# A vision tower, a two-way scan and a router on one core: the closing branch of every engine's loop is announced at the top of the body

**Profiler page.** How to read it: one execution, slowest core, us unless ns; L and a number is a source line. 1 busy time by engine, 2 the same in 40 slices (tenths; PEclk the granted TensorE clock), 3 DMA queues, 4 the chain that set the end, 5 groups by cost and what they waited for, 6 DMA issues and landing times. The chain is left out here.

```text
span 8181.2 us, 116060 instructions
## 1 busy us (share of the span) xinstructions
PE 6725.6 (82%) x33290; PEld 3782.0 (46%) x33290; DVE 6709.8 (82%) x8110; ACT 6220.4 (76%) x13680; POOL 829.6 (10%) x555
## 2 busy tenths in 40 slices
PE   7887877788888888888888888888888888888570
PEld 3444444444444544454444445444444444444240
DVE  2788888888888888888888888888888888888833
ACT  4877767688878887888788878888788878887434
POOL 0144342500000000000000000000000000000075
PEclk8998999999999999999999999999999999999775
DMA  2343333233333333333333333333333333333366
GB/s 98 113 143 122 136 112 116 101 124 136 119 133 124 131 126 133 126 126 131 127 126 124 130 125 126 124 132 123 126 124 136 119 133 126 127 128 123 133 122 203
DMA packets 282797, 1040.75 MB, mean 127 GB/s; under 512 B 37570, under 2 KB 129526, under 8 KB 273824
## 3 DMA queue, kind: packets, MB, share of 16 engines
q1 hardware_dynamic: 248352, 1014.00, 34.6%
q0 software_dynamic: 33792, 21.18, 1.6%
HBM read 955.77 MB, written 90.98 MB: 128 GB/s over the span
## 5 line engine op out<-in xcount | busy, mean ns | idle before, releaser
L880 DVE TENSOR_TENSOR_SCAN hs<-dA,hs 128x1584 f32<-128x1584 f32 x512 | 1766.7, 3450 | 161.7 <-issue 152.8
L1080 PE MATMUL psS<-KM,Q 128*99 128x394 f32 x4096 | 1737.8, 528 | 71.2 <-ACT PTs L622 56.3
L616 ACT ACTIVATE P<-psS,least_s 99x197 f32<-99x197 f32 x4096 | 1469.6, 452 | 146.7 <-DVE least_s L819 138.2
L691 ACT ACTIVATE dA<-dt_,aneg 128x394 f32<-128x394 f32 x2048 | 1207.2, 631 | 164.4 <-DVE hs L880 153.7
L1087 PEld LDWEIGHTS psS<-cst,P 99*99 99x99 f32 x8192 | 945.3, 172 | 822.7 <-ACT P L616 601.7
L1087 PE MATMUL psS<-cst,P 99*99 99x99 f32 x8192 | 1053.7, 262 | 242.2 <-ACT P L616 239.0
L819 DVE TENSOR_REDUCE least_s<-psS 99x2 f32<-99x394 f32 x2048 | 1080.7, 559 | 181.3 <-PE psS L1080 163.6
L622 ACT ACTIVATE PTs<-psS 99x396 f32<-99x396 f32 x2048 | 1012.1, 525 | 276.3 <-PE psS L1087 251.0
L871 DVE TENSOR_TENSOR hs<-hs,u 128x1584 f32<-128x1584 f32 x512 | 921.1, 1799 | 69.2 <-DMA hs<-bc_scratch 69.2
L885 DVE TENSOR_TENSOR hs<-hs,cr 128x1584 f32<-128x1584 f32 x512 | 920.7, 1798 | 0.0
L1172 PE MATMUL psY<-hs,cst 128*128 128x396 f32 x2048 | 779.3, 509 | 123.2 <-DVE hs L889 123.2
(11 more groups left out here) (215 smaller groups left out, 9252.6 us busy)
## 6 DMA issues: line engine op xcount, KB each, us to landing
hs<-bc_scratch SPq DMA_DIRECT2D x512, 792.0 KB, 4.1
cr<-bc_scratch SPq DMA_DIRECT2D x512, 792.0 KB, 5.7
pat<-patches SPq DMA_DIRECT2D x64, 1176.0 KB, 6.9
more_scratch<-zeros SPq DMA_DIRECT2D x64, 197.0 KB, 5.2
rows_scratch<-hs SPq DMA_DIRECT2D x1, 12352.0 KB, 43.0
PTs<-more_scratch SPq DMA_DIRECT2D x24, 512.0 KB, 6.1
sum_scratch<-HW SPq DMA_DIRECT2D x64, 148.5 KB
hs<-rows_scratch SPq DMA_DIRECT2D x24, 386.0 KB, 3.4
```

The lines of the kernel that those rows point to most:

```text
L616: last = nc.scalar.activation(P[:, r, b, m, 0:T], psS[0:CT, 2 * r + b, m * T:(m + 1) * T], ACT.Exp, bias=least_s[:, r, b, m:m + 1], scale= ...
L691: last = nc.scalar.activation(shifted(dA[:, g % 2, k, :]), images(dt_[:, d, :]), ACT.Exp, scale=aneg[:, d, n:n + 1])
L880: nc.vector.tensor_tensor_scan(h, a, h, 0.0, ALU.mult, ALU.add).then_inc(scan_ready, 1)
L1080: mm(psS[0:CT, 2 * r + b, 0:2 * T].rearrange("p (e t) -> p e t", e=2), Q[:, r, b, q * CT:(q + 1) * CT], KM[:, r, h % 2 * 2:h % 2 * 2 + 2, ...
```

**Starting point.**

- median of 3 runs: 8180.4 us
- lowest, highest: 8171.39, 8187.01 us
- the profiled execution: 8183.0 us
- its span: 8181.2 us
- mean granted TensorE clock: 0.944
- TensorE busy (PE): 6725.6 us, 82%
- VectorE busy (DVE): 6709.8 us, 82%
- ScalarE busy (ACT): 6220.4 us, 76%
- GpSimd busy (POOL): 829.6 us, 10%

**Task.**

```python
x = patch_embed(images)                       # (128, 197, 128)
for l in range(2):                            # transformer blocks, 8 heads of 16
    q, k, v = split(rmsnorm(x, ln1) @ wqkv.T)
    x = x + softmax(q @ k.T / 4) @ v @ wo.T
    h2 = rmsnorm(x, ln2)
    x = x + (silu(h2 @ wg.T) * (h2 @ wu.T)) @ wd.T
h = rmsnorm(x, ln_f)
h = layernorm(h + mamba(h, f) + flip(mamba(flip(h), b)))     # 16 states, 4 taps
w, idx = gate(h)                              # 8 of 64 experts, CAP = 256 rows each
h = layernorm(h + experts(h, w, idx))
```

**Modification.**

```diff
             for p in range(LAGS + 1):
                 run(lambda lag: p - lag, p)
-            with eng.Fori(0, STEPS - peel - LAGS - 1) as n:
+            with nc.Fori(0, STEPS - peel - LAGS - 1, engines=[eng.engine], hint_back_edge=True) as n:
                 run(lambda lag: n + (LAGS + 1 - lag), None)
             for p in range(STEPS - peel, STEPS + LAGS):
                 run(lambda lag: p - lag, p)
```

**After the run.** The kernel now needs 2.6% less time.

| | before | after |
|---|---|---|
| median | 8178.4 us | 7967.92 us |
| lowest, highest | 8171.39, 8187.01 us | 7963.51, 7969.53 us |
| ratio, 95% interval | | 0.9741 [0.9724, 0.9758] |
| span of the profiled execution | 8181.2 us | 7961.7 us |
| TensorE, VectorE, ScalarE busy | 82%, 82%, 76% | 84%, 84%, 78% |

The kernel became 210.5 us faster, 3.6 us for each of the 59 times that a loop branches back. Busy times hardly moved (VectorE 6709.8 to 6716.5 us), so idle time went.

What follows compares the result with a forecast made beforehand. VectorE was taken as the limit of the steady body; 2.2 us from its gap and 1.7 us from ScalarE's, 3.9 us times 59, is 230 us, so 8180 less 230 gives 7950 us, range 7870 to 8110.

Steps and rivals of the forecast that it cites:

- both gaps count, in series: Closing branch of the loop: VectorE's and ScalarE's idle gaps both cost time, together 3.9 us a body, 230 us over 59.
- ScalarE's gap: Idle 2.60 us before L597, ScalarE's first operation; closing it was to give 1.7 us in each body.
- VectorE is the limit: Steady loop body of 116.8 us: VectorE works nearly back to back and loses time only in a few gaps.
- VectorE's gap: Idle 2.52 and 2.75 us before VectorE's first operation; closing it was to give 2.2 us in each body.
- a remainder: At each branch back, some 0.4 us of each gap was expected to remain despite the announcement.
- the cap: TensorE's L1118 waits 1.67 us for L810 and could start only that much earlier, limiting ScalarE's gain to 1.7 us.
- What was taken back: Part of the 230 us gain might be lost again to busy engines and late broadcast loads; no size given.
- busy engines and late broadcast loads: TensorE and ScalarE, busy 82% and 76%, and broadcast loads turning up later might take back part of the gain.
- The other side: Announcement lost or target brought in too early: gaps stay, 8200 us; slower by over 0.2% had chance 0.06.
- the price that I gave: If the announcement failed, refetched code was to cost another 0.3 us in each body, giving 8200 us.

**Why the prediction was right, and which terms were off.**

**The main cause.** At each of 59 branches back VectorE and ScalarE stood still for 2.6 us, before the first operation of their next body. Announced a whole body ahead, the branch costs about 0.1 us. The profile before had 152.8 us idle before VectorE's first operation and 157.6 us before ScalarE's, 59 times each, with no releaser; after, both are gone. With VectorE's and ScalarE's loops alone announced the kernel took 7963.07 us beside 8185.29, the whole gain; with only the loops of TensorE, SyncE and GpSimd announced it took 8182.89 us, none of it. With half of the branches back written out as plain code and nothing announced, 29 gaps were left on each engine and the kernel gained 108.2 us, about half. With all loops announced right ahead of the branch instead of at the top, the gaps stayed. So a branch back that is not announced early costs the gap; that the gap is the fetch of the code at the body's top is argued from what follows. The Trainium skill says in "Runtime: NRT & Kernel Launch", section "Instruction fetch mechanics", that a taken branch to a target outside the loaded pages "forces a DMA fetch of the target page before execution can continue". The trace agrees as far as it goes: VectorE's and ScalarE's loops came with 590 packets on the instruction queue q14, 5 for each engine and time around, and these vanished with the announcement. In every gap exactly one packet begins, on VectorE 0.5 us after the engine fell idle and on ScalarE 1.0 us. It takes about 0.4 us and ends 1.6 or 1.2 us before the engine starts again; what fills that rest the trace does not show.

**That both gaps count, in series: right.** I argued that VectorE limits the body, that its own gap is lost outright, and that ScalarE's gap reaches it through the wait of VectorE's L810 for ScalarE's L598, the operation right behind ScalarE's first. That wait fell from 207.3 to 99.1 us, and to 95.5 us with ScalarE's loop alone announced. Bodies in which TensorE's clock drops once and at the same place took 115.13 us before, 113.37 with VectorE's loop alone announced, 113.08 with ScalarE's alone and 111.19 with both: each gap pays, and the two add. That VectorE is the limit was too strong. In the body of 116.8 us from which I read the gaps TensorE was as busy, 102.33 us to VectorE's 100.15:

```profile
4067.02:4183.83 116.81, 102.33 (x508) 57.45 (x506) 100.15 (x108) 94.45 (x208) 0.52 (x1) 0.97 0.35 126
```

And VectorE's gap of 2.6 us was not lost outright: closing it brought 1.8 us.

**The sizes: right in the sum, off in both terms.** I put 2.2 us for VectorE's gap and 1.7 us for ScalarE's. Measured in those bodies they are 1.8 and 2.1 us. VectorE's gap closed further than I assumed, to 0.09 us instead of 0.4 (a remainder that I had taken from no row), but 0.54 us were lost again at once in waits of 0.22 and 0.32 us for operands that ScalarE and TensorE bring later. For ScalarE's gap I had taken TensorE's wait of 1.67 us for L810 as the cap. VectorE gained more than that: with ScalarE's loop alone announced its wait at L810 fell by 1.9 us a body.

**What was taken back: foreseen in kind, not in cause.** I named busy engines and late broadcast loads. The loads did not matter: VectorE's wait for them is 69.2 us before and 69.8 after. The loss goes with TensorE's clock, as far as sorting the bodies by their clock drops can show; no run took the drops away. After the change the bodies alternate between 111.2 us, with one drop to 1.2 GHz of some 3.4 us, and 114.0 us, with two. The steady body went from 116.06 to 112.60 us on average, 3.5 us instead of 3.9. The first bodies, which also carry the router's work, gained more (the fourth to the eleventh took 133.1 us on average before and 128.8 after), and the whole is 210.5 us where 230 were forecast: 7967.92 us against 7950.

**The other side did not happen.** The fear was that the announcement is lost on the way through the body, over the skipped branch of the router, or brings the target too early. No gap is left on either engine. The kernel that announces right ahead of the branch shows what a wasted announcement costs: 18 us in all, 8194.89 beside 8176.85, which is 0.3 us for each of 59 bodies. That is the price that I gave, but by luck: I had put it down to code fetched again, and this kernel has the same 626 packets as the one before, while its two gaps are each 0.11 us longer.

**Open:** how the code of an announced loop gets to its engine. Between 600 and 7300 us neither queue with instruction packets (q14, q8) carries one after the change, where q14 carried 564 before. So the code either stays with the engine from one body to the next or comes by a way that the trace does not record; no run tells which. Open too is why the clock drops more often when only one of the two gaps is closed (1.88 and 2.69 drops for each body, against 1.31 before and 1.49 with both).

**What to carry to other kernels.**

Idle time before the first operation of a loop body that has no releaser, once for each time around, was here the price of the branch back; if it stands on the limiting engine, or on one whose result that engine needs next, announce the branch at the top of the body, with the whole body as lead. Placing it just ahead of the branch brought nothing and cost 0.2%. When two such gaps lie in series on a path that TensorE's clock also touches, test them together: closed one at a time they gave 41.7 and 80.8 us here, together 222.2.

**What the runs showed of the hardware.**

- Only the loops of VectorE and ScalarE brought instruction packets while they ran, 5 for each time around, 8.2 KB a packet (4.84 MB over 590). Not all of them come at the branch. With ScalarE's loop alone announced, VectorE's five begin, in the median, 0.5, 3.0, 19.7, 61.3 and 106.7 us after its gap begins, so that one falls into the gap and the others come while the engine works. The announcement removed all five. TensorE's, SyncE's and GpSimd's loops add no packet, though TensorE's body holds more than 500 matmuls. The Trainium skill, "Runtime: NRT & Kernel Launch", section "Instruction fetch mechanics", gives TensorE room for 2048 instructions and most engines 512, an asymmetry that fits; no run here measured the room.
- Written out, the same body took fewer packets on q14 than the unannounced loop did: 4.2 instead of 10, and about 4 of 16.4 KB on q8 (128 more packets, 2.10 MB, for 30 bodies), without a gap on VectorE or ScalarE.
- An announcement with no lead makes the gap 0.11 us longer on each of the two engines.
- TensorE's clock drops in the steady part to 1.2 GHz for some 3.4 us at a time. After the change the drops stand at three places of the body, 29, 62 and 92 us behind the start of VectorE's L815, which runs once a body, each less than 2 us after a TensorE wait of 1.3 to 1.9 us. This is TensorE's timeline after, ahead of the drops that begin at 4009.8, 4040.6 and 4091.8:

```profile
4008.62 0.59 PE L1087 MATMUL psS<-cst,P 99*99 99x99 f32 x4 [1.89 <-ACT P L616]
...
4040.35 2.83 PE L1111 MATMUL psS<-O,wts 128*128 128x394 f32 x4 [1.32 <-DVE O L824]
...
4090.09 0.59 PE L1087 MATMUL psS<-cst,P 99*99 99x99 f32 x4 [1.83 <-ACT P L616]
```

  The waits stand in every body and the drops do not, so the wait alone doesn't decide it.
- Without a change of any operation, the clock dropped 1.31, 1.88, 2.69 and 1.49 times in bodies of 116.06, 115.65, 115.36 and 112.60 us on average. These are the figures of four kernels with one and the same work; what makes the drops more or fewer is not shown.
